# Attention rows of K and Q: selector matmuls from two fp32r parts in place of three bf16 parts sent through DRAM

**Trace summary.** One profiled execution on the slowest core, in us unless ns is written; L12 is line 12 of the kernel. 1 busy time (PEld: TensorE's weight loads), 2 busy tenths in 40 slices (PEclk: granted clock), 3 DMA queues, 4 the chain that ended last, 5 costly groups with the idle time before them and its releaser, 6 DMA issues.

```text
span 339.4 us, 5459 instructions; the slowest of 8 cores (335.6 to 339.4 us)
## 1 busy us (share of the span) xinstructions
PE 241.3 (71%) x2232; PEld 155.3 (46%) x2232; DVE 191.3 (56%) x379; ACT 128.9 (38%) x220; POOL 54.3 (16%) x87
## 2 busy tenths in 40 slices
PE   6646509398008506499499699798599999799990
PEld 6334109287004102133144244234377887688890
DVE  1699596485007916369078468996723695121116
ACT  4203340476000056365165465687456511111131
POOL 7100000020000000011011111120017244123311
PEclk9965956879755855599699989999789999999996
DMA  6744000015727933378466500000000000000001
GB/s 154 76 59 98 9 1 2 0 36 143 172 103 187 219 103 93 91 220 246 113 201 200 188 0 2 2 2 1 2 2 3 2 2 0 4 2 0 0 2 62
DMA packets 12850, 23.76 MB, mean 70 GB/s; under 512 B 2904, under 2 KB 8984, under 8 KB 12436
## 3 DMA queue, kind: packets, MB, share of 16 engines
q1 hardware_dynamic: 7476, 11.27, 13.1%
q10 hardware_dynamic: 4672, 11.78, 12.4%
q0 software_dynamic: 672, 0.27, 1.1%
HBM read 20.24 MB, written 3.13 MB: 69 GB/s over the span
## 4 chain that ended last, share of the span: by engine, by line
PE 53%; DMA 17%; DVE 13%; SPq 6%; issue 5%; ACT 4%; ACTq 0%; DVEq 0%
PE psum L1484 17%; DMA q_rows<-q_scratch 8%; PE psum L1129 7%; DMA q_rows<-minus_max_rows 6%; PE psum L1112 6%; PE psum L1537 5%; PE psum L1079 5%; SPq L620 3%; SPq L631 2%; PE psum L537 2%; DMA d_fa_reward_by_group<-in_conv_rows 2%; PE psum L1573 2%; DVE max_partial L1005 2%; ACT probabilities L965 2%; PE psum L548 1%
## 5 line engine op out<-in xcount | busy, mean ns | idle before, releaser
L1005 DVE TENSOR_REDUCE max_partial<-psum 128x1 f32<-128x512 f32 (+2 forms) x112 | 64.6, 625 | 59.0 <-PE psum L1079 50.3
L1079 PE MATMUL psum<-k_rows,q_rows 100*128 100x512 bf16 (+2 forms) x160 | 45.8, 351 | 34.8 <-DMA q_rows<-q_scratch 32.9
L965 ACT ACTIVATE probabilities<-psum 128x1024 f32<-128x1024 f32 (+3 forms) x72 | 50.4, 739 | 44.2 <-PE psum L1112 43.7
L1079 PEld LDWEIGHTS psum<-k_rows,q_rows 100*128 100x128 bf16 x160 | 15.8, 109 | 66.1 <-DVE max_partial L1005 26.6
L1112 PE MATMUL psum<-q_rows,k_rows 103*128 103x512 bf16 (+3 forms) x144 | 34.1, 328 | 14.4 <-DMA q_rows<-minus_max_rows 12.1
L1129 PE MATMUL psum<-probabilities,v_rows 128*32 128x512 f32 (+3 forms) x288 | 29.5, 483 | 0.3 <-ACT probabilities L965 0.2
L1484 PE MATMUL psum<-gelu_low,h_T_rounded 128*128 128x512 f32 x64 | 25.0, 391 | 1.8 <-issue 1.8
L117 POOL TENSOR_TENSOR gated_low<-gated_raw,gated_high 128x512 fp32r<-128x512 f32 x14 | 18.1, 1290 | 51.2 <-ACT gated_high L1321 25.9
L904 POOL TENSOR_SCALAR_AFFINE_SELECT probabilities<-probabilities 128x256 f32<-128x256 f32 x32 | 13.3, 417 | 76.9 <-ACT probabilities L965 76.9
L1484 PE MATMUL psum<-gated_low,h_T_rounded 128*128 128x512 f32 x64 | 25.2, 393 | 0.2 <-issue 0.2
L1484 PE MATMUL psum<-gelu_high,h_T_rounded 128*128 128x512 f32 x64 | 25.0, 390 | 0.0
(11 more groups left out here) (210 smaller groups left out, 444.4 us busy)
## 6 DMA issues: line engine op xcount, KB each, us to landing
h_T_raw<-in_h_T ACTq DMA_DIRECT2D x16, 512.0 KB, 11.9
w_T_raw<-in_w_T ACTq DMA_DIRECT2D x6, 512.0 KB, 15.3
k_rows<-k_scratch SPq DMA_DIRECT2D x4, 444.0 KB
k_scratch<-parts SPq DMA_DIRECT2D x4, 384.0 KB, 5.2
k_rows<-k_scratch SPq DMA_DIRECT2D x4, 296.0 KB
x<-in_x SPq DMA_DIRECT2D x1, 1024.0 KB, 7.7
q_scratch<-parts SPq DMA_DIRECT2D x2, 384.0 KB, 7.9
q_rows<-q_scratch SPq DMA_DIRECT2D x4, 192.0 KB
```

The lines of the kernel that those rows point to most:

```text
L965: act.activation(PR[:, gs % RPS, pr, :, off:512], m.ps[:, b0:b0 + 2, off:512], ACT.Exp).then_inc(e_dn, 1)
L1005: v.tensor_reduce(mxp[:, h, tiles, c], bank.rearrange("p (a b) -> p a b", a=number), AX_X, ALU.max).then_inc(red, 1)
L1079: mm = nc.tensor.matmul(m.ps[:, bank, col:col + kn], Q[0:MASKED, HG * n + h, P * i:P * i + P], K[0:MASKED, HG * n + h, k0:k0 + kn], start= ...
```

**Timings so far.**

| | before |
|---|---|
| time, median of 3 runs (us) | 341.96 (341.69 to 343.35) |
| time of the profiled execution (us) | 340.93 |
| its span, slowest core (us) | 339.4 |
| spans of the 8 cores (us) | 335.6 to 339.4 |
| PE, DVE, ACT, POOL busy (us) | 241.3, 191.3, 128.9, 54.3 |
| DMA moved (MB) | 23.76 |

**Reference program.**

```
x = layernorm(x + long_convolution_block(x))             # [4, 1024, 256]
q = x @ Wq;  k, v = split(concat(ctx, x) @ Wkv)          # ctx is [4, 154, 256]; 16 heads of 16
dots = einsum('bhid,bhjd->bhij', q, k) * 16 ** -0.5
dots = where(j > i + 154, -inf, dots)                    # every context key is seen, own keys causally
x = layernorm(x + softmax(dots) @ v @ Wout + bout)
x = layernorm(x + ffn(x))                                # 256 -> 1024 -> 1024 -> 1024 -> 256, ternary weights
```

**Change tried.** Each unit of q or k is cut into two fp32r parts (high and low) that stay in SBUF. TensorE then builds the rows of each head with selector matmuls: a 32-row slice of the high part, the same of the low part, and constant rows (masks and ones) are placed by 0/1 matrices into 64 rows per head, two heads of a pair in one tile of 128 partitions (high, low, high for K; high, high, low for Q; 4 mask rows; 2 rows for the maxima). ScalarE and VectorE copy the result from PSUM into the K and Q rows. The matmuls of scores and max units contract over 52 or 54 rows, the two heads of a pair on the upper and the lower half of the partitions. Two units of q and k and four tiles of V are made between the first group's max units, which use two PSUM banks instead of six. The 154 context keys are two ordinary steps of 78 and 76 keys, the last of each group. The negated maxima go in two fp32r parts, by two DMAs of SyncE's queue. The look at the first four weight pieces moves from the start of attention on ScalarE into the second group. The splits of the projection weights move ahead of the layer norms, and the transposes of x come in two halves.

```diff
-TERMS = ((0, 0), (1, 0), (2, 0), (0, 1), (1, 1), (0, 2))
-
-TERM_RUNS = ((0, 3), (3, 2), (5, 1))
-TR = 16 * len(TERMS)
-MASKED = TR + NO
-MR = MASKED + 3
+CONST = 3 * DH
+MASKED = 3 * DH + NO
+MR = MASKED + 2
+HROWS = 64
+PAIRS = H // 2
+CTX = (78, 76)
...
+        gp.wait_ge(tz_cp, BANKS)
+        gp.memset(m.sel[:, :, :].bitcast(F32), 0.0).then_inc(m.sel_rd, 1)
+        gp.memset(m.selc[:, :, :], 0.0).then_inc(m.sel_rd, 1)
+        gp.wait_ge(m.sel_rd, 2)
+        gp.wait_ge(v_dn, 4)
+        place = same[:, :].rearrange("p (j d) -> p j d", j=2)
+        for k, blocks in ((0, slice(0, 2)), (1, slice(2, 3)), (2, slice(0, 3, 2)), (3, slice(1, 2))):
+            to = m.sel[:, k, :].rearrange("p (j b d) -> p j b d", j=2, d=DH)[:, :, blocks, :]
+            for j in range(2):
+                gp.tensor_copy(to[:, j], place[:, j].unsqueeze(1).to_broadcast([P, to.shape[2], DH])).then_inc(m.sel_rd, 1)
+        for k in range(2):
+            to = m.selc[:, k, :].rearrange("p (j c) -> p j c", j=2)
+            gp.tensor_copy(to[:, :, CONST:MASKED], same[:, 0:NO].unsqueeze(1).to_broadcast([P, 2, NO])).then_inc(m.sel_rd, 1)
+        to = m.selc[:, 0, :].rearrange("p (j c) -> p j c", j=2)[:, :, MASKED:MR]
+        gp.tensor_copy(to, same[:, NO:NO + 1].unsqueeze(1).to_broadcast([P, 2, MR - MASKED])).then_inc(m.sel_rd, 1)
...
-        for high, low, raw in (m.w, m.c):
-            act.activation(high[:, :, :], raw[:, :, :], ACT.Copy).then_inc(w_hi, 1)
+        for to, of in weight_parts(m.w[0]):
+            act.activation(to, of, ACT.Copy).then_inc(w_hi, 1)
+        act.activation(m.c[0][:, :, :], m.c[2][:, :, :], ACT.Copy).then_inc(w_hi, 1)
...
+        hi, v_copy, rows = m.qk_high, m.v_copy, m.row_copy
+        for step, *args in ((deviation, 0, 0), (deviation, 0, 1), (hi, act, 0), (hi, act, 1), (deviation, 1, 0),
+                            (deviation, 1, 1), (v_copy, act, 0), (v_copy, act, 1), (normalise, 0), (normalise, 1),
+                            (deviation, 0, 2), (deviation, 0, 3), (high, 0), (high, 1), (rows, act, 0, 0), (rows, act, 0, 1),
+                            (rows, act, 1, 0), (rows, act, 1, 1), (hi, act, 2), (hi, act, 3), (deviation, 1, 2),
+                            (deviation, 1, 3), (v_copy, act, 2), (v_copy, act, 3), (normalise, 2), (normalise, 3),
+                            (v_copy, act, 4), (v_copy, act, 5), (rows, act, 2, 0), (high, 2), (high, 3)):
             step(*args)
...
+        for n, ((high, of), (low, _)) in enumerate(zip(weight_parts(m.w[0]), weight_parts(m.w[1]))):
+            v.wait_ge(w_hi, n + 1)
+            split_low(v, high, low, of).then_inc(m.wsp, 1)
+        v.wait_ge(w_hi, 4)
+        split_low(v, m.c[0][:, :, :], m.c[1][:, :, :], m.c[2][:, :, :]).then_inc(m.wsp, 1)
...
+        lo = m.qk_low
         for step, *args in ((statistics, 0, 0), (statistics, 0, 1), (centre, 0), (inverse, 0, 0), (centre, 1), (residual, 0),
-                            (inverse, 0, 1), (residual, 1), (shifts, 0), (shifts, 1), (weight_lows,), (statistics, 0, 2),
-                            (statistics, 0, 3), (centre, 2), (inverse, 0, 2), (centre, 3), (residual, 2), (low, 0),
-                            (low, 1), (inverse, 0, 3), (residual, 3), (shifts, 2), (shifts, 3), (low, 2), (low, 3),
-                            (wout_low,)):
+                            (inverse, 0, 1), (residual, 1), (shifts, 0), (shifts, 1), (statistics, 0, 2), (lo, v, 0),
+                            (lo, v, 1), (statistics, 0, 3), (centre, 2), (inverse, 0, 2), (centre, 3), (residual, 2),
+                            (low, 0), (low, 1), (inverse, 0, 3), (residual, 3), (lo, v, 2), (shifts, 2), (lo, v, 3),
+                            (shifts, 3), (m.row_copy_by_dve, v, 2, 1), (wout_low,), (low, 2), (low, 3)):
             step(*args)
...
-    def transposes(pe):
+    def transposes(pe, tg):
         pe.wait_ge(pool, 7)
-        for i in range(4):
-            kt, tg = i % 2, i // 2
-            pe.wait_ge(x1_rd, 4 * tg + 4)
+        pe.wait_ge(x1_rd, 4 * tg + 4)
+        if tg:
+            pe.wait_ge(m.v_cp, 6)
+        for i in range(2 * tg, 2 * tg + 2):
+            kt, bank = i % 2, TR_BANK[i]
             for j in range(4):
-                mm = nc.tensor.transpose(m.ps[:, i, P * j:P * j + P],
+                mm = nc.tensor.transpose(m.ps[:, bank, P * j:P * j + P],
                                          m.x1[:, 4 * tg + j, P * kt:P * kt + P], m.ident[:, :])
             mm.then_inc(tr, 1)
     m.pool = pool
...
+    KQ = KEYS + OWN
+    plan = [("c", 0, L, M), ("c", 1, L, M), ("k", 0, 0, 512), ("k", 1, 0, 512)]
+    plan += [(kind, mt, c0, 512) for mt in range(2) for kind, c0 in (("q", KEYS), ("k", 512))]
     UNITS = len(plan)
-    FIRST_HEADS = 5
-    BANK = (4, 5, 0, 1)
-
-    v_plan = [NT, NT + 1] + list(range(NT))
-    V_BANK = (6, 7, 2, 3)
+    EARLY_UNITS = 6
+    BANK = (4, 5)
+    PAIR_BANK = (0, 2)
...
+    high = Area(nc, m.arena).take("qk_high", [P, 2, KQ], F32R)
+    low = Area(nc, m.rest).take("qk_low", [P, 2, KQ], F32R)
...
+    def pair_bank(n, hp):
+        return PAIR_BANK[hp] if n < EARLY_UNITS else 2
+
+    def qk_high(act, n):
+        kind, mt, c0, cols = plan[n]
+        act.wait_ge(qk_mm, n + 1)
+        act.activation(high[:, mt, c0:c0 + cols], m.ps[:, BANK[n % 2], 0:cols], ACT.Copy,
+                       scale=DH ** -0.5 if kind == "q" else 1.0).then_inc(hi_rd, 1)
+
+    def qk_low(v, n):
+        kind, mt, c0, cols = plan[n]
+        v.wait_ge(hi_rd, n + 1)
+        v.scalar_tensor_tensor(low[:, mt, c0:c0 + cols], m.ps[:, BANK[n % 2], 0:cols], DH ** -0.5 if kind == "q" else 1.0,
+                               high[:, mt, c0:c0 + cols].bitcast(F32), ALU.mult, ALU.subtract).then_inc(lo_rd, 1)
+
+    def rows_of(n, hp):
+        kind, mt, c0, cols = plan[n]
+        first = PAIRS // 2 * mt + 2 * hp
+        to, c0 = (m.Q, 0) if kind == "q" else (m.K, c0)
+        bank = pair_bank(n, hp)
+        return to[:, first:first + 2, c0:c0 + cols], m.ps[:, bank:bank + 2, 0:cols]
+
+    def row_copy(act, n, hp):
+        to, of = rows_of(n, hp)
+        act.wait_ge(row_mm, 2 * n + hp + 1)
+        act.activation(to, of, ACT.Copy).then_inc(row_a[hp], 1)
+
+    def row_copy_by_dve(v, n, hp):
+        to, of = rows_of(n, hp)
+        v.wait_ge(row_mm, 2 * n + hp + 1)
+        v.tensor_copy(to, of).then_inc(row_a[hp], 1)
+
+    def v_copy(act, n):
+        t, rows, c0 = v_plan[n]
+        act.wait_ge(v_mm, n + 1)
+        act.activation(m.V[0:rows, t, :, 0:DH], m.ps[0:rows, V_BANK[n % 2], 0:D].rearrange("p (h d) -> p h d", h=H),
+                       ACT.Copy).then_inc(v_cp, 1)
...
+        for step, *args in ((qk_high, 4), (row_copy, 3, 0), (qk_high, 5), (row_copy, 4, 0), (row_copy, 5, 0), (qk_high, 6),
+                            (v_copy, 6), (row_copy, 6, 0), (qk_high, 7), (v_copy, 7), (row_copy, 7, 0), (v_copy, 8),
+                            (v_copy, 9)):
+            step(act, *args)
...
+        for step, *args in ((qk_low, 4), (row_copy_by_dve, 3, 1), (qk_low, 5), (row_copy_by_dve, 4, 1),
+                            (row_copy_by_dve, 5, 1)):
+            step(v, *args)
...
+    def select(pe, n, halves):
+        kind, mt, c0, cols = plan[n]
+        k, const, rows = (2, m.qc, NO) if kind == "q" else (0, m.kc, NO + 1)
+        cc = 0 if kind == "q" else c0
+        pe.wait_ge(lo_rd, n + 1)
+        for hp in halves:
+            if n >= EARLY_UNITS:
+                rows_free(pe, 1 - hp, n + hp)
+            elif n:
+                rows_free(pe, hp, n)
+        for i in range(3):
+            for hp in halves:
+                for t in range(2):
+                    first, bank = 32 * (2 * hp + t), pair_bank(n, hp) + t
+                    if i < 2:
+                        nc.tensor.matmul(m.ps[:, bank, 0:cols], m.sel[first:first + 32, k + i, :],
+                                         (high, low)[i][first:first + 32, mt, c0:c0 + cols], start=(i == 0), stop=False,
+                                         tile_position=(first, 0))
+                        continue
+                    mm = nc.tensor.matmul(m.ps[:, bank, 0:cols], m.selc[first:first + rows, k // 2, :],
+                                          const[first:first + rows, cc:cc + cols], start=False, stop=True,
+                                          tile_position=(first, 0))
+                if i == 2:
+                    mm.then_inc(row_mm, 1)
...
+    def first_half(pe):
+        pe.wait_ge(m.sel_rd, 13)
+        pe.wait_ge(m.mask_ld, 16 * 8)
         pe.wait_ge(m.tr_l, 2)
-        qk_tile(pe, 2)
-        pe.wait_ge(m.tr_l, 4)
-        for n in range(3, 5):
+        select(pe, 0, BOTH)
+        select(pe, 1, BOTH)
+        for n in range(2, 4):
             qk_tile(pe, n)
         for n in range(2, 6):
             v_tile(pe, n)
-        for n in range(5, 8):
-            qk_tile(pe, n)
-        for n in range(6, 10):
-            v_tile(pe, n)
```

(170 more changed lines are left out.)

189 lines of the change are left out of this document (57 added, 132 removed).

**Outcome.** The kernel now needs 12.2% more time.

The change made the kernel slower: 384.43 us (median of 4, 383.35 to 385.90) against 342.65 us before (341.69 to 344.52), a ratio of 1.122 with a 95% interval of 1.114 to 1.130. The profiled execution took 383.35 us; its slowest core spans 381.6 us.

A forecast was written before the change was run, and what follows sets the result against it. The prediction took transfers, not an engine, to bound the kernel at the change. First scores 15 us earlier plus 8 us within attention gave 23 us, hence 319 us, 8 times in 10 within 308 to 331.

The forecast's parts named there:

- two heads side by side relieve TensorE: Inside attention: TensorE gets relief, VectorE's maxima keep 0.69 us each; 8 us credited, mostly last group and shorter waits.
- The counter-case: Longer chain at half clock, first scores no earlier, TensorE at low clock through attention: about 346 us; slower 0.04.
- first scores were forecast near 124 us: Start of attention: first max unit, its 28 units, splits, copies and the maxima's DMA end near 124, some 15 us earlier.
- its terms: Ahead of attention: 8 us delay, 14 us for three units, max units from near 94, 20 plus 4 us, DMA 7.60.
- the path without DRAM: Ahead of attention: K and Q rows no longer go out to DRAM and back; first scores some 15 us earlier.

**Why the prediction was wrong.**

The forecast was 319 us, 23 us faster; the kernel took 384.43 us, 42 us slower.

**Main cause: with scores and max units in row tiles, each matmul on one half of the array's rows, TensorE stayed at its low clock through attention.** Busy time of the slowest core before, after, and with scores and max units put back on the full array, still in fp32r (PE, PEld, DVE, ACT, POOL; granted clock; DMA share, GB/s):

```profile
135.00:185.00 50.00, 40.12 (x289) 16.51 (x291) 29.72 (x57) 23.66 (x36) 6.71 (x17) 0.85 0.61 178
185.00:235.00 50.00, 43.16 (x340) 16.37 (x332) 38.75 (x65) 30.70 (x46) 8.42 (x19) 0.97 0.13 40
...
135.00:185.00 50.00, 49.29 (x211) 20.71 (x209) 21.43 (x38) 20.49 (x27) 4.47 (x11) 0.50 0.35 116
185.00:235.00 50.00, 49.59 (x219) 21.31 (x221) 22.34 (x41) 26.71 (x37) 4.06 (x10) 0.50 0.23 75
...
135.00:185.00 50.00, 44.44 (x304) 25.38 (x297) 30.87 (x58) 33.57 (x48) 5.07 (x13) 0.97 0.48 148
185.00:235.00 50.00, 45.60 (x307) 22.47 (x305) 34.95 (x64) 30.17 (x47) 5.95 (x14) 0.90 0.01 1
```

Before, the clock was 0.85 and 0.97 in the two halves, after it was 0.50 (1.2 GHz) in both, and on the full array 0.97 and 0.90. There the kernel took 340.02 us: 44.4 us come back. Of the span, 30.9 us come back inside attention and 13.65 ahead of it, and 1.2 us are lost behind it. (That variant sums the two heads of a pair and is no kernel to use.) Either use of the tiles, with the changes of shape that it brings, is enough: with only the max units on the full array the kernel took 378.54 us, with only the scores 419.2 us. The matmuls' records fill 99 of the 100 us after, but a record begins with its weight load where that stands in the open, so they do not say that the array streamed for so long.

**The low clock doubles the time of what is not touched at all.** The products with V are not in row tiles in either kernel. In the chain after, eight of their records over 512 columns take 1.86 us at 0.50 and 0.99 us on a core at the high level; over 384 columns 1.44 us against 0.78 us:

```profile
191.29 1.44 PE psum L1151 x8
...
249.93 1.86 PE psum L1151 x8
```

```profile
220.70 0.78 PE psum L1151 x8
222.93 0.78 PE psum L1151 x8
...
250.45 0.99 PE psum L1151 x8
```

The first two lines are of the slowest core of the kernel after, the others of two other cores in the same execution at the high clock: two over 384 columns on core 4, whose span is 14.6 us shorter, and one over 512 columns on core 7.

**The step that failed: that two heads side by side relieve TensorE, so that VectorE and ScalarE set the pace (a credit of 8 us within attention).** Attention went from 95.7 to 138.0 us, 42.3 us the other way. VectorE's maxima took 0.69 us as forecast, but waited for TensorE. Three things were missed. First, the clock: two scores of 512 columns side by side at the low level stream for 0.43 us, which is what the two took before one after the other at the high level. Second, the changes of tile shape: units and scores are in row tiles, the mask and the products with V are not, and there the next weight load waits until the columns ahead of it are through: all 57 fp32r loads behind a mask stood in the open, against 5 of 57 with the tiles taken away. So a pair of scores with its load took 0.72 us in the chain (220.14 us) against 0.43 us before, and a unit of 512 columns 0.72 us where the full array needed 0.43 us at the same low clock; only some units ran side by side. Third, the loads of fp32r are longer than those of bf16 (0.10 us): 0.29 us at the low clock, and 0.19 us in the feed-forward net at the high one. With bf16 rows in the same tiles the kernel took 351.55 us, 32.9 us less; with bf16 rows on the full array 331.14 us against 340.02 us in fp32r, so the number format costs far more inside row tiles than outside. The pair's two scores in the chain, before and after:

```profile
222.22 0.43 PE psum L1112 x2
```

```profile
220.14 0.72 PE psum L1138 x2
```

**The page "TensorE: Matmul & The Clock Gate" of the Trainium skill, "What's actually happening", says that the gate follows how busy the engine has lately been.** This trace cannot settle that: the records are filled for 19.95 of 20 us at 0.50, open loads included. In "The mechanism" the same page has a weight load pulled ahead of running matmuls when its row group is free or when it goes into the background weight buffer, and then says that a load overlaps a running matmul only where the row groups differ. The trace does not agree with that last sentence: the loads of two scores, one for each tile, ran under two units that streamed in both tiles (171.91 us), and on the full array, where every matmul uses all rows, six fp32r matmuls in 2.90 us show loads that are nearly hidden.

**The counter-case was seen and underrated.** The forecast named a TensorE left at the low clock through attention as the way to lose, at 346 us with a chance of 0.04 for slower. Its kind was right; its size was not. The forecast does not say how 346 is made up; it speaks of a TensorE "left with less work", and by the figures above the low clock and the open loads had used up what the side-by-side heads gave.

**What held, in part by luck.** The first scores were forecast near 124 us. They came at 134.65 us after the change, at 121.00 us with the tiles taken away, and at 120.09 us with bf16 on the full array as well, 19 us earlier than before. The sum was near at a high clock, but not its terms: the first max unit came at 84.20 us without tiles and not at 94, and from there to the first scores it took 37 us and not 30; after the change it came at 86.58 us, and the rest took 48 us. The fastest variant, 331.14 us, still missed 319 us by 12 us. Its attention took 98.2 us and not less than before, and the part behind attention 111.1 us against 104.1 us. In attention, looks at the weights now sit between the second group's exponentials, and scores still wait for maxima (4.83 us of transfer in one group). These are read from its trace and were not tried one by one.

**Left open.** Why the tiles hold the clock low: because half of the array is unused, or because open weight loads interrupt the streaming at each change of shape. With only the max units on the full array all pairs of scores ran side by side and the clock was still 0.50 from 160 to 200 us, which speaks for the second; so does the clock with bf16 loads of 0.10 us, which was often higher. That it still had stretches at 0.52 speaks for the first. No run held one of them fixed while it changed the other, and no variant with tiles but without the changes of shape was tried. The wait of about 3 us in the feed-forward net is not explained either.

**What to carry to other kernels.**

A matmul in a row tile is not half a matmul: read the granted clock of a stretch that already uses such tiles before counting on them, and count an open weight load wherever a matmul follows one of another tile shape. When a change alters the shape of TensorE's work, price the whole stretch at both clock levels, since everything on that engine moves with it: here 42 us. Take parts of a bundle singly: the path without DRAM brought the scores forward by 19 us on the full array, and the tiles that came with it cost 44 us.

**What the runs showed of the hardware that was not expected.**

- An engine recorded as 99% busy (49.59 of 50 us from 185 to 235 us, open weight loads included) stayed at a granted clock of 0.50; with full-array matmuls in the same places it was at 0.90 to 0.97.
- In row tiles of 52 rows an fp32r weight load of 128 columns took 0.29 us at the low clock. Behind the full-array mask it stood in the open in 57 cases of 57, on the full array in 5 of 57; behind another matmul in row tiles it was mostly hidden.
- Cores of one execution left the low level at different times: their spans went from 367.0 to 381.6 us, with mean clocks from 0.748 down to 0.701, though no two differ in their program.
